# A transformer step of 32 sequences: GpSimd's work in another order, and score maxima cut into parts as upper halves

## The chip, the core and the metric

The kernel runs on one core of one Trainium2 chip. Five engines work side by side and meet at semaphores: TensorE (PE) for matrix products, VectorE (DVE), ScalarE (ACT) and GpSimd (POOL) for the work on vectors, SyncE (SP) for most transfers. The metric is the device time of one launch in microseconds, lower is better. Three runs of the kernel before took 605.0, 607.74 and 608.82 us, with 607.74 us as the median.

## The reference, cut to what matters

For each of 32 sequences of 256 tokens with 128 features, the reference takes windows of five tokens, which leaves 252 tokens, and then adds an attention and an expert layer:

```python
h = tok(x)                               # windows of 5 tokens @ W + b
h = h + attn(layernorm(h))               # attn normalises again, and adds its own input
h = h + ffn(layernorm(h))

def attn(x):
    xn = (x - mu) / sqrt(var + EPS) * gamma + beta
    q, k, v = split(xn @ w_qkv)          # 8 heads of 16
    a = softmax(where(causal, -inf, q @ k.T / 4))
    return (a @ v) @ w_out + b_out + x

def ffn(x):
    probs = softmax(x @ Wr + br)         # 8 experts
    e = argmax(probs)
    return max(probs) * (relu(x @ W1[e] + b1[e]) @ W2[e] + b2[e])
```

## The kernel before

There are two parts. The first handles one sequence after another, and is the part that the change touches. It scatters a record for every token into a bin of the token's expert in DRAM. The second reads 70 tiles of 128 records back, runs each through its expert, and scatters the results to the output.

The first part is a software pipeline over 39 steps. In step i, every engine works at several sequences at once: the convolution, the norm factors and the projection to queries and keys belong to sequence i; the natural scores and their maxima to sequence i-2 (n in the code); the transposed scores, their exponentials, the causal select and the first half of the products with the values to i-4 (b); the second half of those products, the output projection and the residual to i-5 (u); the router to i-6 (r); ranks, slots and the scatter to i-7 (q). Nothing plans this at run time. Each engine's program is written out by hand as `step(i)`: a loop over the heads 0 to 7, in which other work is put behind or in front of a head. An engine takes its instructions in that order and waits for semaphores with `wait`. Steps 0 to 9 and the last ones are written out, steps 10 to 29 are a loop of four steps a turn, in which a wait costs register instructions of its engine.

GpSimd's step is the list in `step` at L531. Eight times, `keep_causal` (L471, the instruction at L477) zeroes the part of the tile `P` above the diagonal once ScalarE has written the head's exponentials (L568). Between them stand: `norm_factor2` (L506: two small instructions, a power at L514, one product at L516) for the second layer norm, `norm_factors` (L480: three small instructions from L487 on, a power at L492, two small ones) for the token norm, `add_bias` (L502), and two calls of `scatter` (L527), one for each half of the sequence's tokens.

Who waits for GpSimd: VectorE's `normalise` (L806) needs the power of L492. TensorE transposes its result (L1029), ScalarE copies it (L579), TensorE projects to queries and keys (L1039), ScalarE copies these (L588, L593), and only then takes the exponential of head 7 (L568), which GpSimd's eighth select waits for. TensorE's `values(b, 0)` (L1086, L1089) stands behind head 5 and waits for the first four selects of the same step; the transpose of L1029 stands behind it, at head 6:

```python
if hd == 5 and b.live():
    values(b, 0)          # waits for sel_sb, the count of selects, at 4 of this sequence
```

ScalarE's `normalise2` (L638) waits for `norm_factor2`.

On VectorE, `row_max` (L742) leaves three negated maxima for each head and token. Behind the eighth head they are made into two, and each is cut into three bf16 parts whose sum is the f32 number (L750 to L768). TensorE transposes the parts (`max_transpose`, L1093, behind head 1 of the next step).

## Time and profile before

| | |
|---|---|
| median of three runs | 607.74 us |
| the profiled execution's own time | 606.83 us |
| its span | 605.1 us |
| first part of the kernel | to about 494 us |
| busy: PE, DVE, ACT, POOL | 483.5, 442.3, 358.9, 392.3 us |
| mean granted TensorE clock | 0.918 of full speed |

The page puts no engine above 80% of the span, so a busy share alone names no limit. In the middle of the first part the shares are higher: in the 13.70 us from 324.30 on, PE is busy for 12.44 us, DVE for 11.66, POOL for 10.13 and ACT for 9.79. The page's chain of work that ended last is made of GpSimd (23%), PE (20%), VectorE (12%), ScalarE (7%), and of time in which the profile shows no wait ("issue", 23%).

### The profile page before, as it was taken

The numbers are of one execution on the slowest core, as the hardware profiler recorded it, in microseconds if no ns is written. First come the engines' busy times: TensorE is split into PE (matmuls) and PEld (weight loads), VectorE is DVE, ScalarE is ACT, GpSimd is POOL, SyncE is SP. The second block draws the span as 40 slices with busy tenths as digits, with TensorE's granted clock in tenths as the row PEclk, the third lists the DMA queues.
The fourth block names the chain that finished last, engine by engine and source line by source line (L and its number), as shares of the span: only waits on it lengthen the run. The fifth ranks groups of instructions, "written<-read, shape, count | busy, mean of one in ns | idle before, by whom it ended". The sixth has DMA issues, their size and how long they took to land.

```text
span 605.1 us, 17544 instructions
## 1 busy us (share of the span) xinstructions
PE 483.5 (80%) x4393; PEld 400.7 (66%) x4393; DVE 442.3 (73%) x1685; ACT 358.9 (59%) x910; POOL 392.3 (65%) x766
## 2 busy tenths in 40 slices
PE   5788899898898899899889889999787517877660
PEld 4576787777777777777777777777564315666550
DVE  4666788888878888888887888888885444756650
ACT  1434677677676677667777677777766205544430
POOL 3213557776777776777777776677767423777774
PEclk9687999999999999999999999999999657877885
DMA  2333553533344433333344433333320035555530
GB/s 79 87 111 92 149 161 116 145 115 109 108 136 122 119 116 104 112 112 109 107 114 126 127 114 112 104 103 105 106 88 28 27 105 158 165 146 152 154 96 19
DMA packets 67456, 67.44 MB, mean 111 GB/s; under 512 B 35139, under 2 KB 58447, under 8 KB 67410
## 3 DMA queue, kind: packets, MB, share of 16 engines
q1 hardware_dynamic: 60498, 53.92, 32.0%
q0 software_dynamic: 6336, 12.47, 6.3%
q10 hardware_dynamic: 576, 0.53, 0.3%
q8 instruction: 19, 0.31, 0.2%
q14 instruction: 27, 0.22, 0.1%
HBM read 40.46 MB, written 26.48 MB: 111 GB/s over the span
## 4 chain that ended last, share of the span: by engine, by line
POOL 23%; issue 23%; PE 20%; DVE 12%; ACT 7%; DMA 7%; DVEq 2%; POOLq 2%; SPq 2%; ACTq 0%
PE ps L1039 6%; POOL rstd L492 5%; POOL rstd L514 4%; POOL P L477 4%; DMA out_dram<-y,tile_in 3%; ACT P L568 3%; PE ps L1019 3%; DVE z L806 2%; PE ps L1029 2%; DVEq L303 2%; PE ps L1127 2%; POOL base L502 2%; ACT qk L588 2%; POOL out_dram L553 2%; POOL bins L527 1%
## 5 line engine op out<-in xcount | busy, mean ns | idle before, releaser
L477 POOL TENSOR_SCALAR_AFFINE_SELECT P<-P 126x252 f32<-126x252 f32 x256 | 113.0, 453 | 80.8 <-ACT P L568 79.1
L742 DVE TENSOR_REDUCE nmax<-ps 126x3 f32<-126x378 f32 x256 | 137.7, 541 | 14.1 <-PE ps L1063 11.9
L568 ACT ACTIVATE P<-ps 126x378 f32<-126x378 f32 x256 | 121.0, 485 | 37.3 <-PE ps L1075 35.8
L553 POOL DMA_INDIRECT out_dram<-y,tile_in x70 | 69.9, 999 | 35.6 <-DVE y L982 18.0
L527 POOL DMA_INDIRECT bins<-rec,slot x64 | 69.3, 1082 | 29.9 <-issue 18.4
L1019 PE MATMUL ps<-tok_w_sb,xT 128*126 128x128 f32 x640 | 86.2, 285 | 1.4 <-DMA tok_b_sb<-in_L_tok_b_dram 1.4
L1019 PEld LDWEIGHTS ps<-tok_w_sb,xT 128*126 128x126 f32 x640 | 81.4, 202 | 2.0 <-DMA tok_b_sb<-in_L_tok_b_dram 1.8
L1073 PE MATMUL ps<-Q,K 99*126 99x252 bf16 x256 | 74.1, 290 | 0.6 <-ACT P L568 0.6
L1063 PE MATMUL ps<-causal,ident_bf 126*126 126x252 bf16 x256 | 70.5, 275 | 0.0
L1061 PE MATMUL ps<-K,Q 96*126 96x252 bf16 x256 | 70.3, 275 | 0.0
L1059 PE MATMUL ps<-K,Q 96*126 96x126 bf16 x256 | 58.2, 227 | 3.1 <-DMA K<-splits 1.6
L1075 PE MATMUL ps<-Q,K 99*126 99x126 bf16 x256 | 55.7, 218 | 0.0
L806 DVE TENSOR_SCALAR z<-h,mv,rstd 126x128 f32<-126x128 f32 x64 | 25.3, 405 | 41.4 <-POOL rstd L492 41.3
L1230 PE MATMUL ps<-tT,expert 128*128 128x128 f32 x140 | 37.9, 359 | 21.7 <-DVE expert L968 21.7
L1230 PEld LDWEIGHTS ps<-tT,expert 128*128 128x128 f32 x140 | 26.1, 232 | 29.5 <-DVE expert L968 26.0
L697 ACT ACTIVATE hidT<-ps,expert 128x128 f32<-128x128 f32 x70 | 25.8, 368 | 33.1 <-PE ps L1230 30.3
L968 DVE COPY expert<-experts 128x385 f32 x70 | 25.4, 367 | 26.0 <-issue 26.0
L1073 PEld LDWEIGHTS ps<-Q,K 99*126 99x126 bf16 x256 | 34.9, 136 | 14.2 <-issue 12.4
L1086 PE MATMUL ps<-P,V 126*32 126x252 f32 x512 | 42.7, 390 | 0.5 <-POOL P L477 0.4
L1059 PEld LDWEIGHTS ps<-K,Q 96*126 96x126 bf16 x256 | 34.7, 136 | 6.9 <-DMA K<-splits 3.0
L1075 PEld LDWEIGHTS ps<-Q,K 99*126 99x126 bf16 x256 | 35.2, 138 | 2.1
L514 POOL TENSOR_TENSOR rstd<-var_e,neg_half 126x2 f32<-126x2 f32 x32 | 34.2, 1069 | 2.7
(167 smaller groups left out, 1278.5 us busy)
## 6 DMA issues: line engine op xcount, KB each, us to landing
splits<-parts SPq DMA_DIRECT2D x96, 126.0 KB, 2.3
Q<-splits SPq DMA_DIRECT2D x96, 126.0 KB
K<-splits SPq DMA_DIRECT2D x96, 126.0 KB
tile_in<-bins SPq DMA_DIRECT2D x70, 129.0 KB, 2.1
xt<-in_x_dram SPq DMA_DIRECT2D x32, 128.0 KB, 2.5
out_dram<-y,tile_in POOLq DMA_INDIRECT x70, 2.2
experts<-in_L_ffn_W_dram SPq DMA_DIRECT2D x2, 512.0 KB
bins<-rec,slot POOLq DMA_INDIRECT x64, 3.3
```

The costliest lines, as they stand in the source:

```text
L477: g.affine_select(out=diag, in_=diag, compare_op=ALU.is_ge, fill=0.0, base=0, pattern=[[0, 2], [1, HALF]], channel_multiplier=-1).then_inc ...
L527: g.indirect_dma_start(bins, bass.IndirectOffsetOnAxis(ap=slot[0:HALF, c, n:n + 1], axis=0), rec[0:HALF, c, n, :], None, bounds_check=E * ...
L553: g.indirect_dma_start(out.rearrange("b t u -> (b t) u"), bass.IndirectOffsetOnAxis(ap=tile_in[:, t.r % RING, IDCOL:REC].bitcast(I32), axi ...
L568: a.activation(P[0:HALF, hd, :], ps[0:HALF, TRN + hd % 2, 0:TRI], ACT.Exp).then_inc(exp_sb, 1)
L742: v.tensor_reduce(nmax3[0:HALF, b.r % 2, hd, :], ps[0:HALF, NAT + hd % 2, 0:TRI].rearrange("p (c s) -> p c s", c=3), AX.X, ALU.max, negate ...
L1019: last = mm(ps[0:HALF, M1, n * D:(n + 1) * D], xT[:, b.r % 2, n * HALF + k:(n + 1) * HALF + k], tok_w_sb[:, k, :], start=(k == 0), stop=(k ...
L1059: mm(ps[0:HALF, bank, 0:HALF], Q[0:ROWS, c, hd, 0:HALF], K[0:ROWS, c, hd, 0:HALF], start=True, stop=False, skip_group_check=True)
L1061: mm(ps[0:HALF, bank, HALF:TRI], Q[0:ROWS, c, hd, HALF:T], K[0:ROWS, c, hd, :], start=False, stop=False, skip_group_check=True)
L1063: mm(bass_diag(ps[0:HALF, bank, 0:TRI]), ident_bf[0:HALF, 0:HALF], causal[0:HALF], start=False, stop=True, skip_group_check=True).then_inc ...
L1073: mm(ps[0:HALF, bank, 0:T], K[0:MROWS, c, hd, 0:HALF], Q[0:MROWS, c, hd, :], start=True, stop=True, skip_group_check=True)
L1075: mm(ps[0:HALF, bank, T:TRI], K[0:MROWS, c, hd, HALF:T], Q[0:MROWS, c, hd, HALF:T], start=False, stop=True, skip_group_check=True).then_in ...
L1230: mm(ps[:, 2 + c, 0:128], expert[:, b.r % 4, 0:D], tT[:, c, :], start=True, stop=True).then_inc(hid_ps, 1)
```

## The change

On GpSimd, the order inside a step changes: `norm_factors` goes ahead of the third select (it stood behind the fourth); `norm_factor2` goes from behind the first select to behind the eighth, ahead of `add_bias`, and works there on sequence u = i-5, one step earlier than before in the pipeline; both scatters go from behind the third and the sixth select to the end of the step. No GpSimd instruction is added or taken away.

On VectorE, the parts of the maxima stay f32 numbers in one tile, and a part is the upper half of such a number, read as bf16 in place by a view of every second 16 bits. So the copy of the first maximum (L750) and the two casts (L756, L764) go, and three instructions are left of six. They also stand earlier: all three ahead of `first_rest` (L781). The eight row maxima now write with a stride. TensorE's `max_transpose` reads the view of every second 16 bits.

```diff
--- before.py
+++ after.py
@@ -127,10 +127,7 @@
         Q = sb("Q", [128, 4, HEADS, T], BF16)
         K = sb("K", [128, 4, HEADS, T], BF16)
         V = sb("V", [128, 4, 2, HEADS, 32])
-        nmax3 = sb("nmax3", [128, 2, HEADS, 3])
-        nmax = sb("nmax", [128, 2, HEADS])
-        nmax_rest = sb("nmax_rest", [128, 2, HEADS])
-        nmax_parts = sb("nmax_parts", [128, 2, 2, PARTS, HEADS], BF16)
+        nmax = sb("nmax", [128, 2, 3, PARTS, HEADS])
         nmaxT = sb("nmaxT", [PARTS * HEADS, 2, T], BF16)
         P = sb("P", [128, HEADS, TRI])
         oT = sb("oT", [128, 2, T])
@@ -204,7 +201,7 @@
         third_out = [sem(f"third_out{n}") for n in range(2)]
         stack_in = [sem(f"stack_in{n}") for n in range(2)]
         nat_ps, max_sb = sem("nat_ps"), sem("max_sb")
-        nm_sb, nmp1, nmr1, nmp2, nmp3 = (sem(n) for n in ("nm_sb", "nmp1", "nmr1", "nmp2", "nmp3"))
+        nm_sb, nmp2, nmp3 = (sem(n) for n in ("nm_sb", "nmp2", "nmp3"))
         nmT_ps, nmT_sb = sem("nmT_ps"), sem("nmT_sb")
         max_in = [sem(f"max_in{n}") for n in range(2)]
         trn_ps, exp_sb, sel_sb, av_ps = sem("trn_ps"), sem("exp_sb"), sem("sel_sb"), sem("av_ps")
@@ -277,6 +274,10 @@
 
             return parts[:, c, 2 - n:4 + n:1 + 2 * n, :]
 
+        def upper(a):
+
+            return a.bitcast(BF16)[..., 1::2]
+
         def bass_diag(a):
 
             return bass.AP(a.tensor, a.offset, [list(a.ap[0]), [T, 2], [1, HALF]])
@@ -529,20 +530,20 @@
                                      oob_is_err=False).then_inc(scattered[b.r % 4], 16)
 
             def step(i):
-                b, r, q = i.lag(4), i.lag(6), i.lag(7)
+                b, u, q = i.lag(4), i.lag(5), i.lag(7)
                 for hd in range(HEADS):
+                    if hd == 2 and i.live():
+                        norm_factors(i)
                     if b.live():
                         keep_causal(b, hd)
-                    if hd == 0 and r.live():
-                        norm_factor2(r)
-                    if hd == 2 and q.live():
-                        scatter(q, 0)
-                    if hd == 3 and i.live():
-                        norm_factors(i)
-                    if hd == 5 and q.live():
-                        scatter(q, 1)
-                    if hd == 7 and i.live():
-                        add_bias(i)
+                    if hd == 7:
+                        if u.live():
+                            norm_factor2(u)
+                        if i.live():
+                            add_bias(i)
+                        if q.live():
+                            scatter(q, 0)
+                            scatter(q, 1)
 
             pipeline(pool, step)
 
@@ -739,33 +740,29 @@
             def row_max(b, hd):
 
                 wait(dve, nat_ps, b, per=HEADS, upto=hd + 1)
-                v.tensor_reduce(nmax3[0:HALF, b.r % 2, hd, :],
+                if hd == 0:
+                    wait(dve, nmT_ps, b.lag(2))
+                v.tensor_reduce(nmax[0:HALF, b.r % 2, :, 0, hd],
                                 ps[0:HALF, NAT + hd % 2, 0:TRI].rearrange("p (c s) -> p c s", c=3),
                                 AX.X, ALU.max, negate=True).then_inc(max_sb, 1)
 
 
-            def negate_max(b):
+            def second_max(b):
                 c = b.r % 2
                 wait(dve, max_sb, b, per=HEADS)
-                v.tensor_copy(nmax[0:HALF, 0, :], nmax3[0:HALF, c, :, 0])
-                v.tensor_tensor(nmax[0:HALF, 1, :], nmax3[0:HALF, c, :, 1], nmax3[0:HALF, c, :, 2], ALU.min).then_inc(nm_sb, 1)
-
-            def max_part0(b):
+                v.tensor_tensor(nmax[0:HALF, c, 1, 0, :], nmax[0:HALF, c, 1, 0, :], nmax[0:HALF, c, 2, 0, :],
+                                ALU.min).then_inc(nm_sb, 1)
+
+            def max_part1(b):
+                c = b.r % 2
                 wait(dve, nm_sb, b)
-                wait(dve, nmT_ps, b.lag(2))
-                v.tensor_copy(nmax_parts[0:HALF, b.r % 2, :, 0, :], nmax[0:HALF]).then_inc(nmp1, 1)
-
-            def max_rest(b):
-                wait(dve, nmp1, b)
-                v.tensor_tensor(nmax_rest[0:HALF], nmax[0:HALF], nmax_parts[0:HALF, b.r % 2, :, 0, :], ALU.subtract).then_inc(nmr1, 1)
-
-            def max_part1(b):
-                wait(dve, nmr1, b)
-                v.tensor_copy(nmax_parts[0:HALF, b.r % 2, :, 1, :], nmax_rest[0:HALF]).then_inc(nmp2, 1)
+                v.tensor_tensor(nmax[0:HALF, c, 0:2, 1, :], nmax[0:HALF, c, 0:2, 0, :], upper(nmax[0:HALF, c, 0:2, 0, :]),
+                                ALU.subtract).then_inc(nmp2, 1)
 
             def max_part2(b):
+                c = b.r % 2
                 wait(dve, nmp2, b)
-                v.tensor_tensor(nmax_parts[0:HALF, b.r % 2, :, 2, :], nmax_rest[0:HALF], nmax_parts[0:HALF, b.r % 2, :, 1, :],
+                v.tensor_tensor(nmax[0:HALF, c, 0:2, 2, :], nmax[0:HALF, c, 0:2, 1, :], upper(nmax[0:HALF, c, 0:2, 1, :]),
                                 ALU.subtract).then_inc(nmp3, 1)
 
             def third_parts(b):
@@ -924,9 +921,8 @@
                     v.memset(K[ROWS:MROWS, 2 * i.n:2 * i.n + 2], 1.0).then_inc(s_fill, 1)
                 turn((row_max, n, 5), (hits, r), (record_id, r))
                 turn((first_hit, r), (row_max, n, 6), (one_expert, r), (exp_sum, r))
-                turn((residual, u), (row_max, n, 7), (residual_stats, u), (negate_max, n), (residual_moments, u), (max_part0, n),
-                     (record_gate, r), (max_rest, n), (first_rest, i), (max_part1, n))
-                turn((max_part2, n))
+                turn((residual, u), (row_max, n, 7), (residual_stats, u), (second_max, n), (residual_moments, u), (max_part1, n),
+                     (record_gate, r), (max_part2, n), (first_rest, i))
 
             pipeline(dve, step)
 
@@ -1098,7 +1094,7 @@
                 wait(pe, nmT_sb, b.lag(1))
                 for n in range(2):
                     last = tp(ps[0:PARTS * HEADS, MID, n * HALF // 2:(n + 1) * HALF // 2].bitcast(BF16),
-                              nmax_parts[0:HALF, b.r % 2, n].rearrange("p s h -> p (s h)"), ident_bf[0:HALF, 0:HALF])
+                              upper(nmax[0:HALF, b.r % 2, n].rearrange("p s h -> p (s h)")), ident_bf[0:HALF, 0:HALF])
                 last.then_inc(nmT_ps, 1)
 
             def heads_transpose(b):
```

GpSimd's order from the first select of a step (step 9, written out) to the power of the token norm. P is the tile of exponentials, `bins` the DRAM bins of the scatter, the second var_e and rstd those of the token norm. Before:

```order
L477 AFFINE_SELECT P<-P 126x2x126 [waits exp_sb]
L511 TENSOR_SCALAR neg_m<-mv 126x2 [waits mv2_sb,z3_sb]
L512 TENSOR_SCALAR var_e<-mv 126x2
L514 TENSOR_TENSOR rstd<-var_e,neg_half 126x2 [waits pool_var2]
L516 TENSOR_TENSOR neg_mz<-neg_m,rstd 126x2 [waits pool_rstd2]
L477 AFFINE_SELECT P<-P 126x2x126 [waits exp_sb] x2
L527 DMA bins<-rec,slot 65664x258 [waits z3_sb,id_sb,slot_sb,gate_sb]
L477 AFFINE_SELECT P<-P 126x2x126 [waits exp_sb]
L487 TENSOR_SCALAR var_e<-mv 126x2 [waits base_part,mv_sb,z_sb]
L488 TENSOR_SCALAR neg_m<-mv 126x2
L489 TENSOR_SCALAR var_e<-mv 126x2
L492 TENSOR_TENSOR rstd<-var_e,neg_half 126x4 [waits pool_var]
```

The same engine in the changed kernel, from behind the eighth select of a step to the same power in the next step:

```order
L512 TENSOR_SCALAR neg_m<-mv 126x2 [waits mv2_sb,z3_sb]
L513 TENSOR_SCALAR var_e<-mv 126x2
L515 TENSOR_TENSOR rstd<-var_e,neg_half 126x2 [waits pool_var2]
L517 TENSOR_TENSOR neg_mz<-neg_m,rstd 126x2 [waits pool_rstd2]
L503 TENSOR_TENSOR base<-base_h,o_bias 126x256 [waits base_part]
L528 DMA bins<-rec,slot 65664x258 [waits z3_sb,id_sb,slot_sb,gate_sb]
L528 DMA bins<-rec,slot 65664x258
L478 AFFINE_SELECT P<-P 126x2x126 [waits exp_sb] x2
L488 TENSOR_SCALAR var_e<-mv 126x2 [waits base_part,mv_sb,z_sb]
L489 TENSOR_SCALAR neg_m<-mv 126x2
L490 TENSOR_SCALAR var_e<-mv 126x2
L493 TENSOR_TENSOR rstd<-var_e,neg_half 126x4 [waits pool_var]
```

Between the last select of one step and the token norm's power of the next there stood one scatter and four selects; there stand now two scatters and two selects, and the third and fourth select follow the power.

VectorE's order from behind the eighth row maximum's statistics to the end of a step. Before:

```order
L750 COPY nmax<-nmax 126x8
L751 TENSOR_TENSOR nmax<-nmax 126x8
L838 BN_AGGR mv<-stats 126x2
L839 BN_AGGR mv<-stats 126x2
L756 CAST nmax_parts<-nmax 126x2x8
L883 RECIPROCAL rec<-lsum 126x2
L760 TENSOR_TENSOR nmax_rest<-nmax,nmax_parts 126x16
L781 TENSOR_TENSOR rest<-qk,parts 128x504
L764 CAST nmax_parts<-nmax_rest 126x2x8
L768 TENSOR_TENSOR nmax_parts<-nmax_rest,nmax_parts 126x2x8
```

And in the changed kernel:

```order
L753 TENSOR_TENSOR nmax<-nmax 126x8
L835 BN_AGGR mv<-stats 126x2
L836 BN_AGGR mv<-stats 126x2
L759 TENSOR_TENSOR nmax<-nmax 126x2x8
L880 RECIPROCAL rec<-lsum 126x2
L765 TENSOR_TENSOR nmax<-nmax 126x2x8
L778 TENSOR_TENSOR rest<-qk,parts 128x504
```

The last instruction of the maxima now stands ahead of the subtraction of 504 columns, and the next row maximum follows that subtraction directly.

## Rows read from the trace of the kernel before

**Rows 1.** Timeline, POOL, token norm powers of steps 7 and 31 (start, us, engine, line, names).

```profile
98.42 1.04 POOL L492 TENSOR_TENSOR rstd<-var_e,neg_half 126x4 f32<-126x4 f32 x1
...
427.13 1.04 POOL L492 TENSOR_TENSOR rstd<-var_e,neg_half 126x4 f32<-126x4 f32 x1
```

**Rows 2.** Timeline, POOL, from one step's eighth select to the next one's (idle in brackets).

```profile
324.30 0.91 POOL L477 TENSOR_SCALAR_AFFINE_SELECT P<-P 126x252 f32<-126x252 f32 x1 [2.10 <-ACT P L568]
325.18 0.72 POOL L502 TENSOR_TENSOR base<-base_h,o_bias 126x256 f32 x1
...
326.23 0.19 POOL L511 TENSOR_SCALAR neg_m<-mv 126x2 f32<-126x2 f32 x1
...
328.19 0.76 POOL L477 TENSOR_SCALAR_AFFINE_SELECT P<-P 126x252 f32<-126x252 f32 x2
329.48 1.08 POOL L527 DMA_INDIRECT bins<-rec,slot  x1 [0.53 <-issue]
330.58 0.42 POOL L477 TENSOR_SCALAR_AFFINE_SELECT P<-P 126x252 f32<-126x252 f32 x1
331.09 0.19 POOL L487 TENSOR_SCALAR var_e<-mv 126x2 f32<-126x2 f32 x1
...
331.87 1.04 POOL L492 TENSOR_TENSOR rstd<-var_e,neg_half 126x4 f32<-126x4 f32 x1
...
333.30 0.76 POOL L477 TENSOR_SCALAR_AFFINE_SELECT P<-P 126x252 f32<-126x252 f32 x2
334.27 1.09 POOL L527 DMA_INDIRECT bins<-rec,slot  x1 [0.22 <-issue]
...
337.98 0.81 POOL L477 TENSOR_SCALAR_AFFINE_SELECT P<-P 126x252 f32<-126x252 f32 x1 [2.18 <-ACT P L568]
```

**Rows 3.** Timeline, PE, heads 5 to 7 of that step.

```profile
332.02 0.63 PE L1086 MATMUL ps<-P,V 126*32 126x252 f32 x8
...
333.19 0.27 PE L1063 MATMUL ps<-causal,ident_bf 126*126 126x252 bf16 x1
333.84 0.43 PE L1029 MATMUL ps<-ident,z 126*128 126x126 f32 x2 [0.38 <-DVE z L806]
...
334.73 0.69 PE L1039 MATMUL ps<-zT,w_q 128*128 128x252 f32 x2
```

**Rows 4.** Timeline, DVE, in the same step.

```profile
324.27 0.68 DVE L781 TENSOR_TENSOR rest<-qk,parts 128x504 f32<-128x504 f32 x1
...
325.86 0.54 DVE L742 TENSOR_REDUCE nmax<-ps 126x3 f32<-126x378 f32 x1
...
326.67 0.68 DVE L774 TENSOR_TENSOR parts<-rest,parts 128x504 bf16<-128x504 f32 x1
...
329.39 0.15 DVE L799 BATCH_NORM_AGGREGATE mv<-stats 126x2 f32<-126x6 f32 x1
...
332.95 0.35 DVE L806 TENSOR_SCALAR z<-h,mv,rstd 126x128 f32<-126x128 f32 x1 [1.30 <-POOL rstd L492]
```

**Rows 5.** Timeline, POOL, the second norm's power in step 33.

```profile
445.57 0.72 POOL L514 TENSOR_TENSOR rstd<-var_e,neg_half 126x2 f32<-126x2 f32 x1
```

**Rows 6.** Timeline, PE, three waits of over a microsecond.

```profile
25.42 0.68 PE L1029 MATMUL ps<-ident,z 126*128 126x126 f32 x2 [2.70 <-DVE z L806]
26.56 1.21 PE L1039 MATMUL ps<-zT,w_q 128*128 128x252 f32 x2 [0.46 <-ACT zT L579]
...
37.35 0.43 PE L1029 MATMUL ps<-ident,z 126*128 126x126 f32 x2 [1.28 <-DVE z L806]
...
455.46 0.23 PE L1100 MATMUL ps<-ident_bf,nmax_parts 126*24 126x126 bf16 x1 [1.26 <-DVE nmax_parts L768]
```

**Rows 7.** Windows: stretch, us; busy PE, PEld, DVE, ACT, POOL; clock; DMA share, GB/s.

```profile
24.30:31.00 6.70, 4.78 (x16) 3.52 (x17) 4.87 (x5) 2.72 (x7) 1.50 (x4) 0.50 0.44 129
...
37.90:41.20 3.30, 2.96 (x11) 2.52 (x12) 0.66 (x2) 1.90 (x6) 0.72 (x1) 0.50 0.37 109
```

**Rows 8.** Timeline, PE, the values' products at the low clock.

```profile
468.50 1.07 PE L1086 MATMUL ps<-P,V 126*32 126x252 f32 x8
```

## The prediction

> **What bounds the kernel now.** I read the busy shares first (no engine above 80% of the span), then the chain of waits, then the timeline of one middle step, engine by engine. The chain comes back in every step to the same loop, and the timeline shows why. From one eighth select to the next [rows 2] a step lasts 337.98 − 324.30 = 13.68 us. It falls into two stretches. In the first, GpSimd works without a break from its eighth select to the end of the token norm's power, at 331.87 + 1.04 = 332.91: 8.61 us. In the second, GpSimd's result makes a round through the other engines: VectorE had waited 1.30 us for it and normalises at once [rows 4], TensorE had waited 0.38 us and transposes at 333.84, projects at 334.73 [rows 3], ScalarE copies and takes the eighth exponential, and GpSimd, idle for 2.18 us, gets its eighth select at 337.98 [rows 2]. Both waits name the engine ahead in the loop, so the loop is closed, and any time added to it is added to each step. From the power of step 7 to that of step 31 there are 24 such steps, (427.13 − 98.42) / 24 = 13.70 us each [rows 1].
>
> One side wait matters later. The products with the values for heads 0 to 3 begin at 332.02 [rows 3], 7.72 us after the eighth select. They need the fourth select, which was done at 330.58 + 0.42 = 331.00 [rows 2], so GpSimd is a full microsecond early and the wait costs nothing.
>
> **The change, part 1: the order on GpSimd.** I lay the new order out from the eighth select, with starts and durations of [rows 2].
> - Eighth select until the next instruction: 325.18 − 324.30 = 0.88.
> - Second norm factors, start to the following instruction: 328.19 − 326.23 = 1.96, sum 2.84. Their input is there, since VectorE finishes it before the eighth select now.
> - Bias addition 0.72, sum 3.56.
> - First scatter with the gap in front of it 0.53 + 1.08, second 0.22 + 1.09: 2.92, sum 6.48. Their inputs are a step old or were ready long before.
> - Two selects: the first half of 0.76, the second with the waits behind it 331.09 − 330.58 = 0.51: 0.89, sum 7.37. The token moments are ready at 329.39 + 0.15, which is 5.24 after the select [rows 4], so they aren't waited for.
> - Three small instructions and the power: 332.91 − 331.09 = 1.82, sum 9.19, where it was 8.61. The first stretch grows by 0.58: a scatter has come in, two selects have gone out.
> - Third and fourth select: the factors take 333.30 − 331.09 = 2.21 from their start, so 7.37 + 2.21 = 9.58, and 0.76 for the two gives 10.34.
>
> The last line is what costs. TensorE's products for heads 0 to 3 now wait for selects that stand behind the norm factors; they can start at 10.4 instead of 7.72. Queued behind them on TensorE are the scores of head 6 and then the very transpose that carries the loop. From the products' start to where the transpose can be issued there are 1.3 us (332.02 to just behind the start of the last product of head 6 at 333.19 [rows 3]), so the transpose starts at 11.7, although its input is ready at about 10.1. From the transpose to the eighth select it is 337.98 − 333.84 = 4.14 as before. The new step lasts 11.7 + 4.14 = 15.84 us, **2.16 us more** than 13.68. Over 24 steps that is 52 us. The few steps before step 7 have no scatters yet but the same third and fourth selects; I take 1 us for each of three. At the far end, the step after the last norm factors still waits for its first four selects behind two scatters: 2 us. In the drain the second factors come a little earlier: −1 us. Together 56 us.
>
> Moving the scatters later delays only their landing, and nobody waits for a record before the second part; the record's buffer is used again four sequences later. SP's queue is not touched.
>
> **Part 2: the maxima on VectorE.** Three of six small instructions go, and the row maximum that starts at 325.86 could start when the subtraction is done, at 324.27 + 0.68 = 324.95 [rows 4]: 0.9 us earlier. VectorE is not in the first stretch, and idles 1.30 us in each step waiting for GpSimd. So I cost this at nothing, and cover is not even needed: it would pay only if the loop above went away. TensorE's transpose of the maxima may lose a wait of some tenths, which only makes TensorE arrive earlier at the products that wait for the selects.
>
> **Part 3: TensorE's clock.** TensorE still reaches those products at 7.72 us after the eighth select at the latest and can't start until 10.4: at least 2.7 us of wait in every step, where it had 0.38 for the transpose [rows 3]. After a wait of 2.70 us, at 25.42, the stretch from 24.30 to 31.00 has a granted clock of 0.50, that is 1.2 GHz instead of 2.4; after the wait of 1.28 us at 37.35 it is 0.50 from 37.90 to 41.20 [rows 6, 7]. One wait of 1.26 us, at 455.46, was followed by products at full speed (0.23 for the small one [rows 6]). Of the two short waits one was followed by a fall and one was not; the long one was, and the new wait is as long. I expect the clock to fall in most steps, just when TensorE is in the loop. The price: the products with the values take 1.07 instead of 0.63, the projection 1.21 instead of 0.69 [rows 3, 6, 8], a factor of 1.7 to 1.75. The TensorE work in the loop is 1.3 us to the transpose, 334.73 − 333.84 = 0.89 to the projection, and about 1.1 for its two halves: 3.3 us, which the factor turns into 5.7, so 2.4 us if the low clock covers all. The lower bound is nothing, if it doesn't fall. The two low stretches last 6.7 and 3.3 us, one longer than the 5.7 us, one about half of it, and they needn't begin with the products. I take 1.7 us for 25 steps: 42 us.
>
> The sum is 606.8 + 56 + 42 = **705 us**, against the profiled execution's own time of 606.83; the median of the runs is 0.9 higher, which changes nothing here.
>
> **A rule weighed.** Two pieces of the first stretch look blocked rather than long: the eighth select takes 0.91, another one 0.42 [rows 2], while VectorE's 504-column subtraction runs from 324.27 [rows 4]; and the second norm's power takes 0.72 where VectorE is quiet [rows 5], but its group here is 1.96 long with the other such subtraction at 326.67 in its midst. The sum above takes both at their blocked length, as the subtractions keep their places. The Trainium skill, SBUF — State Buffer, section Who interferes with whom, says that a VectorE instruction with two SBUF inputs and a GpSimd instruction that reads SBUF shut each other out, the later one waiting for the whole of the earlier, while one that only writes isn't held up. By that rule, subtractions that come to lie beside a scatter would block nothing, and that is rival C.
>
> **Rivals.**
> - **B, the selects wait but the clock holds**: 606.8 + 56 = 663 us. For it: the wait at 455.46. Against it: the new wait is more than twice as long. 20%.
> - **C, the blocks go**: the subtractions fall beside the scatters. The select gets 0.91 − 0.42 = 0.49 shorter and the power about 0.45, so the step is 14.9 instead of 15.84, TensorE's wait is still near 2 us; 24 × 1.2 + 4 gives 640 at full clock and about 670 with half of the clock's price. Against it: VectorE's subtraction follows ScalarE's copy, ahead of the eighth exponential, as before. 10%.
> - **D, faster**: the loop is not GpSimd's. If the gaps of 0.53 and 0.22 in front of scatters and the 0.88 behind the select are slack that closes once the order changes, and the fourth select is done before 7.7 us, then TensorE never waits for it, and what is left is VectorE's relief of 0.9 us a step: 606.8 − 24 × 0.9 = 585 us. It decides at 7.7 us; against it, the sum above without its gaps (0.53, 0.22 and the 0.46 that the eighth select takes beyond 0.42) is still 9.1, and the idle rows of VectorE and TensorE put GpSimd in the loop. 4%.
> - **E, nothing happens**, because what GpSimd loses ahead of the selects is won by the earlier second factors and the relief on VectorE: 602 to 612. 4%.
> - **A, the forecast**: 60%. The last 2% are for worse, both the full price of the clock and longer blocks: 735.
>
> **The numbers.** The point is A's, 705. Its own range goes from 685 (the clock falls in half of the steps) to 725 (2.4 us in each). B and C lie at 640 to 670. To leave out no more than 2 in 10 the range goes from 650 to 728. A change of under 1%, 6 us, can't be told from none in this kernel. Faster by more: 4%; within: 5%; slower: 91%.
>
> **What would show it.** In the new profile the eighth selects should be 15.5 to 18 us apart; the products with the values of head 0 (one of two in a step) should carry an idle time of 2 to 3 us released by GpSimd's select, where they had none; VectorE's wait for the token norm's power should vanish or shrink while TensorE's wait for the normalised tokens is gone; the granted clock of the middle should read 7 or 8 tenths instead of 9 or 10; the parts of the maxima should take about 0.17 us each. If the selects are 13.7 us or less apart, the sum for GpSimd is wrong; if they are 15.8 apart at a clock of 1.00, part 3 is.

## The result, and the profile after

Four runs of the changed kernel took 686.6 to 688.1 us, median 687.5 us, beside 606.95 us for the kernel before: a ratio of 1.133, 95% interval 1.129 to 1.137. It is slower by 80 us. The profiled execution took 686.64 us, with a span of 684.9 us and a granted clock of 0.872 of full speed (before: 605.1 us and 0.918).

From the page of the changed kernel, the span, the busy shares, the granted clock in 40 slices and three groups (line, engine, operation, busy us and mean ns, then the idle time just before and its releaser):

```profile
span 684.9 us, 17443 instructions
PE 510.9 (75%) x4393; PEld 432.2 (63%) x4393; DVE 420.3 (61%) x1589; ACT 356.4 (52%) x910; POOL 386.5 (56%) x766
...
PEclk9886899999999999998889999999999655998875
...
L478 POOL TENSOR_SCALAR_AFFINE_SELECT P<-P 126x252 f32<-126x252 f32 x256 | 109.7, 452 | 164.3 <-ACT P L569 163.9
L1082 PE MATMUL ps<-P,V 126*32 126x252 f32 x512 | 46.4, 419 | 76.0 <-POOL P L478 75.9
L803 DVE TENSOR_SCALAR z<-h,mv,rstd 126x128 f32<-126x128 f32 x64 | 25.1, 403 | 52.5 <-POOL rstd L493 52.5
```

The work hardly changed: VectorE has 22 us less of it, GpSimd 6 us less, TensorE 27 us more, and TensorE's instruction count is the same, so its matmuls got slower. VectorE waits for the token norm's power for 52.5 us in all, where it waited 41.4. The second group is the new wait: the products with the values stand 76 us behind GpSimd's select. In [rows 3] the same product had no idle time.

One step of the changed kernel on GpSimd, from an eighth select to the next (timeline: start, us, engine, line, operation, names, count, idle time before in brackets):

```profile
344.82 0.88 POOL L478 TENSOR_SCALAR_AFFINE_SELECT P<-P 126x252 f32<-126x252 f32 x1 [4.42 <-ACT P L569]
...
346.20 0.69 POOL L515 TENSOR_TENSOR rstd<-var_e,neg_half 126x2 f32<-126x2 f32 x1
...
348.29 1.09 POOL L528 DMA_INDIRECT bins<-rec,slot  x1 [0.41 <-DVE slot L900]
349.69 0.99 POOL L528 DMA_INDIRECT bins<-rec,slot  x1 [0.30 <-DVE mv L796]
350.70 0.76 POOL L478 TENSOR_SCALAR_AFFINE_SELECT P<-P 126x252 f32<-126x252 f32 x2
...
352.32 1.04 POOL L493 TENSOR_TENSOR rstd<-var_e,neg_half 126x4 f32<-126x4 f32 x1
...
353.85 1.46 POOL L478 TENSOR_SCALAR_AFFINE_SELECT P<-P 126x252 f32<-126x252 f32 x4
...
361.13 0.40 POOL L478 TENSOR_SCALAR_AFFINE_SELECT P<-P 126x252 f32<-126x252 f32 x1 [4.14 <-ACT P L569]
```

TensorE in the same step:

```profile
354.74 0.63 PE L1082 MATMUL ps<-P,V 126*32 126x252 f32 x8 [2.44 <-POOL P L478]
...
356.02 0.40 PE L1025 MATMUL ps<-ident,z 126*128 126x126 f32 x2
356.23 1.04 PE L1123 MATMUL ps<-w_out_sb,cT 128*126 128x128 f32 x4
357.06 1.09 PE L1035 MATMUL ps<-zT,w_q 128*128 128x252 f32 x2
```

The power ends at 353.36, 8.54 us after the eighth select: as early as before [rows 2]. VectorE, which had waited for it, has the first half of the normalised tokens ready at 353.84 (timeline of DVE):

```profile
353.49 0.35 DVE L803 TENSOR_SCALAR z<-h,mv,rstd 126x128 f32<-126x128 f32 x1 [1.63 <-POOL rstd L493]
```

But the transpose that carries them starts only at 356.02, because the products in front of it in TensorE's program waited until 354.74 for the fourth select. That is the lost time. The clock falls behind that wait. In the windows of this stretch (stretch, us; busy PE, PEld, DVE, ACT, POOL; clock; DMA share, GB/s) the second one is all at half the clock:

```profile
352.40:356.30 3.90, 1.56 (x24) 1.28 (x25) 2.15 (x10) 0.67 (x2) 2.83 (x7) 0.99 0.44 131
356.50:359.50 3.00, 3.00 (x13) 2.56 (x13) 1.11 (x4) 1.72 (x6) 0.40 (x1) 0.50 0.00 0
359.50:362.00 2.50, 2.50 (x28) 2.50 (x27) 2.07 (x10) 1.74 (x5) 0.87 (x2) 0.97 0.14 43
```

And two whole steps, from power to power, the first with such a fall and the second without:

```profile
352.32:368.61 16.29, 13.34 (x126) 11.75 (x126) 11.05 (x42) 9.49 (x25) 9.71 (x22) 0.90 0.30 88
368.61:384.24 15.63, 12.23 (x128) 10.45 (x126) 10.79 (x42) 10.21 (x26) 10.00 (x21) 1.00 0.38 114
```

From the power of step 7 at 104.44 to that of step 31 at 499.84 a step takes 16.47 us on average, where it took 13.70 [rows 1]. Nineteen of the 24 steps read 0.89 or 0.90 and average 16.7 us; five read 1.00 and average 15.6 us. The 24 steps account for 66.7 us of the 79.8 us of span, what lies ahead of and behind them for 13.1 us.

### The profile page after: what moved, and what is told of

The parts are those of the page before. It is cut to its first block, busy times and chain, and to the rows that moved or that the text cites. A ratio compares the mean times of both kernels' runs of the same rounds, so it can differ in the third digit from the quotient of the medians.

```text
span 684.9 us, 17443 instructions
## 1 busy us (share of the span) xinstructions
PE 510.9 (75%) x4393; PEld 432.2 (63%) x4393; DVE 420.3 (61%) x1589; ACT 356.4 (52%) x910; POOL 386.5 (56%) x766
## 4 chain that ended last, share of the span: by engine, by line
PE 38%; POOL 20%; issue 16%; DVE 11%; ACT 5%; DMA 4%; DVEq 2%; SPq 1%; POOLq 1%; ACTq 0%
PE ps L1015 8%; PE ps L1035 6%; POOL P L478 5%; PE ps L1082 5%; POOL rstd L493 5%; POOL bins L528 4%; PE ps L1069 3%; PE ps L1123 3%; PE ps L1085 2%; DMA out_dram<-y,tile_in 2%; PE ps L1059 2%; PE ps L1057 2%; ACT P L569 2%; DVE nmax L745 2%; POOL out_dram L554 2%
## 5 line engine op out<-in xcount | busy, mean ns | idle before, releaser
L478 POOL TENSOR_SCALAR_AFFINE_SELECT P<-P 126x252 f32<-126x252 f32 x256 | 109.7, 452 | 164.3 <-ACT P L569 163.9
L1082 PE MATMUL ps<-P,V 126*32 126x252 f32 x512 | 46.4, 419 | 76.0 <-POOL P L478 75.9
L528 POOL DMA_INDIRECT bins<-rec,slot x64 | 66.9, 1045 | 24.0 <-issue 11.1
L1069 PE MATMUL ps<-Q,K 99*126 99x252 bf16 x256 | 78.4, 307 | 0.9 <-ACT P L569 0.9
L1059 PE MATMUL ps<-causal,ident_bf 126*126 126x252 bf16 x256 | 73.9, 289 | 0.0
L1057 PE MATMUL ps<-K,Q 96*126 96x252 bf16 x256 | 73.7, 288 | 0.0
L1082 PEld LDWEIGHTS ps<-P,V 126*32 126x32 f32 x512 | 13.0, 111 | 83.1 <-issue 82.2
L1071 PE MATMUL ps<-Q,K 99*126 99x126 bf16 x256 | 58.5, 229 | 0.0
L803 DVE TENSOR_SCALAR z<-h,mv,rstd 126x128 f32<-126x128 f32 x64 | 25.1, 403 | 52.5 <-POOL rstd L493 52.5
L1069 PEld LDWEIGHTS ps<-Q,K 99*126 99x126 bf16 x256 | 37.3, 146 | 17.6 <-issue 15.0
L589 ACT ACTIVATE qk<-ps,qk_bias 128x252 f32<-128x252 f32 x64 | 26.6, 467 | 25.5 <-PE ps L1035 25.5
L1071 PEld LDWEIGHTS ps<-Q,K 99*126 99x126 bf16 x256 | 38.1, 149 | 2.7 <-issue 1.0
```

The lines of the kernel that those rows point to most:

```text
L478: g.affine_select(out=diag, in_=diag, compare_op=ALU.is_ge, fill=0.0, base=0, pattern=[[0, 2], [1, HALF]], channel_multiplier=-1).then_inc ...
L528: g.indirect_dma_start(bins, bass.IndirectOffsetOnAxis(ap=slot[0:HALF, c, n:n + 1], axis=0), rec[0:HALF, c, n, :], None, bounds_check=E * ...
L1057: mm(ps[0:HALF, bank, HALF:TRI], Q[0:ROWS, c, hd, HALF:T], K[0:ROWS, c, hd, :], start=False, stop=False, skip_group_check=True)
L1059: mm(bass_diag(ps[0:HALF, bank, 0:TRI]), ident_bf[0:HALF, 0:HALF], causal[0:HALF], start=False, stop=True, skip_group_check=True).then_inc ...
L1069: mm(ps[0:HALF, bank, 0:T], K[0:MROWS, c, hd, 0:HALF], Q[0:MROWS, c, hd, :], start=True, stop=True, skip_group_check=True)
L1071: mm(ps[0:HALF, bank, T:TRI], K[0:MROWS, c, hd, HALF:T], Q[0:MROWS, c, hd, HALF:T], start=False, stop=True, skip_group_check=True).then_in ...
```

## The experiments

"Step" is the mean of the 24 steps between the powers of steps 7 and 31, "low" the number of them whose granted clock reads 0.89 to 0.91 instead of 1.00. Each ratio is against the kernel before as run beside that row, with medians from 605.5 to 607.8 us; so compare rows by their ratios where a few microseconds matter. In the diffs, nested conditions stand on one line.

| kernel | median us | ratio, 95% interval | step us | low |
|---|---|---|---|---|
| before | 607 | 1 | 13.70 | 0 |
| the change | 687.5 | 1.133 [1.129, 1.137] | 16.47 | 19 |
| e1, new order, old maxima | 678.8 | 1.120 [1.117, 1.123] | 16.18 | 17 |
| e2, old order, new maxima | 604.8 | 0.999 [0.997, 1.001] | 13.70 | 0 |
| e3, token factors behind the fourth select | 636.9 | 1.051 [1.047, 1.054] | 14.92 | 6 |
| e4, values' products behind the projection | 613.5 | 1.013 [1.010, 1.017] | 14.10 | 0 |
| e5, TensorE kept busy in the wait | 659.4 | 1.089 [1.086, 1.092] | 15.58 | 0 |
| e6, before, scatters last | 688.1 | 1.136 [1.133, 1.139] | 16.55 | 20 |
| e7, before, token factors early | 697.3 | 1.152 [1.148, 1.154] | 17.08 | 24 |
| e8, before, second factors last | 598.5 | 0.986 [0.983, 0.988] | 13.44 | 0 |
| e9, the change, thirds later | 685.2 | 1.126 [1.122, 1.130] | 16.45 | 19 |
| f1, the change, scatters in the middle | 579.1 | 0.956 [0.954, 0.959] | 12.64 | 0 |
| f3, before, scatters in the middle | 594.7 | 0.979 [0.977, 0.982] | 13.06 | 0 |
| f4, f1 with the old maxima | 584.1 | 0.961 [0.959, 0.964] | 12.68 | 0 |

### e1 and e2: which of the two parts costs

e1 is the kernel before with the new list on GpSimd; e2 is the changed kernel with the old list. The lists are those of the diff:

```diff
 e1, GpSimd's step (VectorE as before)
+                    if hd == 2 and i.live():
+                        norm_factors(i)
...
-                    if hd == 2 and q.live():
-                        scatter(q, 0)
...
+                            scatter(q, 0)
+                            scatter(q, 1)
```

> The kernel before with the new order on GpSimd alone; the maxima are cut into parts as before. Theory (the loop through GpSimd's third and fourth select and TensorE's products sets the step): nearly the whole loss comes from the order, so 685 to 690 us, as the changed kernel (687.5). Rival (the upper halves cost something, by the strided writes of the maxima or TensorE's view of every second 16 bits): well below 680.

> The changed kernel with GpSimd's old order: only the maxima are cut as upper halves. Theory: VectorE idled 1.3 us a step ahead of the normalisation and is not in the loop, so 604 to 608 us, no difference from before (607). Rival (VectorE's relief of 0.9 us a step pays): 585 to 595. Second rival (it costs): over 612.

The order alone gives 678.8 us, the maxima alone 604.8 us. So the order is what costs, and the maxima by themselves are worth nothing. But on top of the new order the new maxima cost another 1.3%, some 8 us, where nothing was expected: e1 came out below the 685 to 690 us of its theory. e9 takes that up.

VectorE's relief leaves GpSimd's stretch (from the eighth select of a step to the end of the token norm's power) as long as it was, but not its parts. In the steps shown VectorE's second subtraction of 504 columns starts 1.54 us behind the eighth select in e2 (325.25) and 2.37 us behind it before [rows 2 and 4]. The power of the second factors is now free, 0.72 us in all 24 steps, where it averaged 1.15; but the second select, which lasted 0.38 us from its start to the next instruction's, lasts 0.89 on average. The stretch is 8.64 us against 8.63. From POOL and DVE of e2:

```profile
326.79 0.93 POOL L478 TENSOR_SCALAR_AFFINE_SELECT P<-P 126x252 f32<-126x252 f32 x1
...
326.79 0.67 DVE L771 TENSOR_TENSOR parts<-rest,parts 128x504 bf16<-128x504 f32 x1
```

### e4: the wait taken off the transpose

On TensorE, the products with the values of heads 0 to 3 go behind the projection, so the loop's transpose no longer stands behind them:

```diff
-                    if hd == 5 and b.live():
-                        values(b, 0)
...
                             project_qk(i)
+                        if b.live():
+                            values(b, 0)
```

> The changed kernel, GpSimd's order untouched, but TensorE issues the products with the values of heads 0 to 3 behind the projection to queries and keys, so that the transpose of the normalised tokens is no longer queued behind them. Theory: the loop falls back to GpSimd's stretch, 369.65 - 361.13 = 8.5 us, plus 0.93 to the transpose and 4.14 back to the eighth select, 13.6 us a step, TensorE no longer idles long enough to lose its clock, and the time is 602 to 615 us. Rival (the step is longer because GpSimd's own stretch is longer): it stays over 650.

613.5 us, at full clock in all 24 steps. GpSimd keeps its new order, and 74 us of the 80 are gone. The fourth select still stands behind the power; what made it dear was which instruction stood behind its waiter. The step is 14.10, 0.4 us over the kernel before, and half a microsecond more than expected. These 0.4 us are not the price of the late select: GpSimd's stretch averages 9.04 us here and 8.63 in the kernel before. Part of it is a wait for the statistics of the second norm at its start, which the change has not got:

```profile
357.35 0.64 POOL L512 TENSOR_SCALAR neg_m<-mv 126x2 f32<-126x2 f32 x1 [0.55 <-DVE mv L836]
```

TensorE's transpose waits for the normalised tokens in 23 of the 24 steps, by 1.18 to 1.50 us, and none of these waits is followed by a fall of the clock:

```profile
352.33 0.43 PE L1025 MATMUL ps<-ident,z 126*128 126x126 f32 x2 [1.24 <-DVE z L803]
```

### e5: what the clock is worth

36 small bf16 products stand on TensorE ahead of the waiting ones, into an unused piece of PSUM, so that TensorE works through most of the wait:

```diff
+                    if hd == 5 and b.live() and i.live():
+                        wait(pe, h_sb, i)
+                        if r.live():
+                            wait(pe, lg_sb, r)
+                        for _ in range(36):
+                            mm(ps[0:HALF, M1, 256:256 + HALF], ident_bf[0:HALF, 0:HALF], ones_bf[0:HALF], ...)
```

> The changed kernel with 36 small bf16 products of TensorE (126 x 126, their result is read by nobody) in front of the products with the values of heads 0 to 3, where TensorE waits 2.2 to 3.0 us for GpSimd. Theory (the low clock behind this wait costs about 1 us in 19 of 24 steps): the granted clock of the middle goes back to 1.00 and the time falls by 15 to 25 us, to 662 to 672 us; the step is 15.6 us. Rival (the longer steps come from GpSimd's blocked instructions, not from the clock): within 5 us of 687.

659.4 us: 28 us less than the changed kernel and a little below what was expected, by work that is of no use. The timeline of PE shows a wait of 0.95 us where there were over 2:

```profile
365.36 2.23 PE L1204 MATMUL ps<-ones_bf,ident_bf 126*126 126x126 bf16 x36
...
368.54 0.63 PE L1082 MATMUL ps<-P,V 126*32 126x252 f32 x8 [0.95 <-POOL P L478]
```

No step has a low clock. The step is 15.58 us: that is the change without its clock, 1.88 us a step and 45 us in 24 steps, with what the maxima's timing adds to the new order in it. Against it, the clock costs the changed kernel 16.47 − 15.58 = 0.89 us a step, 21 us, and outside the 24 steps another 6 us.

### e3, e6 and e7: one piece of the order at a time

e3 is the changed kernel with the token factors behind the fourth select again, so that products and transpose wait for nothing but the sum of GpSimd's instructions:

```diff
-                    if hd == 2 and i.live():
-                        norm_factors(i)
                     if b.live():
                         keep_causal(b, hd)
+                    if hd == 3 and i.live():
+                        norm_factors(i)
```

> The changed kernel with one thing undone: the token norm factors stand behind the fourth select again; both scatters and the second factors stay at the end of the step. Loop theory: the fourth select is done 7.4 to 7.9 us after the eighth and TensorE hardly waits for it, the power ends 0.76 us later than in the changed kernel (9.3 to 9.8), the step is 14.2 to 14.8 us at a clock of 1.00, and the time is 618 to 632 us. Rival (the scatters at the end are the cost, not the selects): over 650.

636.9 us, 5 us above what was expected. The stretch averages 9.56 us, nearly 1 us more than in the kernel before, and TensorE's transpose waits for the normalised tokens instead of the products for the select, by 1.13 to 1.34 us in 23 of 24 steps. In six steps that is followed by a low clock. e4 had waits as long without a fall, so the length of a wait doesn't settle whether the clock falls; what does, these runs leave open.

e6 is the kernel before with nothing changed but both scatters at the end of the step:

```diff
-                    if hd == 2 and q.live():
-                        scatter(q, 0)
...
-                    if hd == 5 and q.live():
-                        scatter(q, 1)
...
                         if hd == 7 and i.live():
                             add_bias(i)
+                        if q.live():
+                            scatter(q, 0)
+                            scatter(q, 1)
```

> The kernel before with only the two scatters moved to the end of the step. Loop theory: the stretch from the eighth select to the power takes in the second scatter (0.30 + 0.99 us) and loses nothing, so the step is 14.7 to 15.0 us, TensorE waits for the power and not for the fourth select, and the time is 628 to 640 us. Rival (only the place of the norm factors matters): 605 to 612.

688.1 us, 48 us above the top of what was expected, with the second factors still behind the first select. The timelines of POOL, ACT and PE show a second loop that the argument had not looked at:

```profile
335.14 0.89 POOL L477 TENSOR_SCALAR_AFFINE_SELECT P<-P 126x252 f32<-126x252 f32 x1 [3.04 <-ACT P L571]
...
336.94 1.09 POOL L527 DMA_INDIRECT bins<-rec,slot  x1 [0.21 <-issue]
338.34 0.99 POOL L527 DMA_INDIRECT bins<-rec,slot  x1 [0.30 <-issue]
...
341.05 0.19 POOL L516 TENSOR_TENSOR neg_mz<-neg_m,rstd 126x2 f32<-126x2 f32 x1
```

```profile
341.28 0.88 ACT L641 ACTIVATE rec<-rec,neg_mz,rstd 126x128 f32<-126x128 f32 x2 [2.15 <-POOL neg_mz L516]
342.07 0.35 ACT L605 COPY V<-ps 126x256 f32<-126x256 f32 x1
...
342.67 0.41 PE L1141 MATMUL ps<-ident,rec 126*128 126x126 f32 x2 [2.75 <-ACT V L605]
```

The second factors, now behind two scatters, are ready 6 us after the eighth select. ScalarE stands still for 2.15 us at its second normalisation, and TensorE for 2.75 us behind that. Behind it the clock falls: 20 of the 24 steps read 0.90 or 0.91 and last 16.8 us on average, the four others, which only the edge of a low stretch touches (0.96 to 0.98), 15.3. The change has this cured: it moves the second factors ahead of the scatters. e3 shows it. It is e6 with that move added (and with the new maxima, which by themselves are worth nothing), and takes 636.9 instead of 688.1 us. So the two moves belong together, and the sum of what e6 and e7 lose, 83 and 92 us, says nothing about the whole, which loses 80.

e7 is the kernel before with only the token factors ahead of the third select:

```diff
+                    if hd == 2 and i.live():
+                        norm_factors(i)
                     if b.live():
                         keep_causal(b, hd)
...
-                    if hd == 3 and i.live():
-                        norm_factors(i)
```

> The kernel before with only the token norm factors moved ahead of the third select; a scatter still stands behind that select. Loop theory: the power ends at about 7.1 us after the eighth select (it was 8.6), but the fourth select comes at 9.9, TensorE waits about 2.2 us for it and loses its clock in part: 15.3 to 16.4 us a step, 643 to 675 us. Rival (what counts is when the power is done): faster than before, 585 to 595.

697.3 us, the slowest, and 22 us above the top of what was expected: the clock falls in all 24 steps, and the step of 17.08 us is longer than the 15.3 to 16.4 of the theory. The fourth select has the factors and a scatter between itself and the second, and the factors are now so early that GpSimd waits for their input. From POOL and PE:

```profile
342.25 0.19 POOL L487 TENSOR_SCALAR var_e<-mv 126x2 f32<-126x2 f32 x1 [1.18 <-DVE mv L804]
...
345.40 1.09 POOL L527 DMA_INDIRECT bins<-rec,slot  x1 [0.56 <-issue]
346.52 1.11 POOL L477 TENSOR_SCALAR_AFFINE_SELECT P<-P 126x252 f32<-126x252 f32 x3
```

```profile
347.08 0.63 PE L1091 MATMUL ps<-P,V 126*32 126x252 f32 x8 [2.50 <-POOL P L477]
```

The wait of 2.50 us for the select is the same one as in the change, and the cost of moving the factors ahead of the selects shows without the scatters' move.

### e8: the second factors at the end, alone

```diff
-                    if hd == 0 and r.live():
-                        norm_factor2(r)
...
+                        if u.live():
+                            norm_factor2(u)
                         if i.live():
                             add_bias(i)
```

> The kernel before with one part of the change alone: the second norm factors move from behind the first select of a step to the step's end, ahead of the bias addition, and act on the sequence whose values are then ready. Both scatters and the token-norm factors keep their places. By the loop theory the sum of GpSimd's stretch from the eighth select to the end of the token-norm power is unchanged (the same instructions stand in it), so 602 to 608 us, a step of 13.7 us. By the rival, that the second factors' place has a price of its own (a wait for the values' side that GpSimd takes at its end, or a later delivery to ScalarE), the time moves by more than 1%: 611 us or more, or 600 or less.

598.5 us, 1.5% less than before: the rival, that this place has a price of its own. The step shrinks by 0.26 us, and so does GpSimd's stretch, from 8.63 to 8.37 us on average. The timeline of POOL shows where:

```profile
361.88 0.72 POOL L514 TENSOR_TENSOR rstd<-var_e,neg_half 126x2 f32<-126x2 f32 x1
362.69 0.42 POOL L516 TENSOR_TENSOR neg_mz<-neg_m,rstd 126x2 f32<-126x2 f32 x1
```

The power takes 0.72 us in each of 24 steps, where it averaged 1.15: it now starts half a microsecond ahead of VectorE's second subtraction of 504 columns (361.88 and 362.38). The small product behind it takes up a part of that, 0.41 on average instead of 0.19. The same instructions, in another order, have another sum.

### e9: why the maxima cost on top of the new order

The changed kernel, with VectorE's second subtraction of 504 columns (`third_parts`, L771, two SBUF inputs; the expectation below calls it a maximum) behind the second row maximum instead of ahead of it:

```diff
-                turn((row_max, n, 0), (positions, q), (own_position, q), (third_parts, j))
-                turn((slot_sum, q), (row_max, n, 1), (slot_number, q))
+                turn((row_max, n, 0), (positions, q), (own_position, q))
+                turn((slot_sum, q), (row_max, n, 1), (slot_number, q), (third_parts, j))
```

> The changed kernel with VectorE's 504-column maximum of two SBUF inputs (the thirds) moved behind the second row maximum, so that it falls beside GpSimd's scatters and no longer beside the second factors' power. It tests why the old maxima on the new order gave 678.8 us and the new ones 687.5. By the theory that this instruction and the power shut each other out, the power takes 0.7 us each time instead of 0.7 to 1.2, the GpSimd stretch goes from 8.71 us to about 8.4 us, and the time to 677 to 683 us. By the rival, that the meeting has no part in it, the time stays at 684 to 690 us. If the later thirds delay VectorE's own chain it is above 690 us.

685.2 us and a step of 16.45: no gain that can be told from none. But the rows show that the theory's premise holds and its sum does not. POOL and DVE of the changed kernel:

```profile
377.61 1.21 POOL L515 TENSOR_TENSOR rstd<-var_e,neg_half 126x2 f32<-126x2 f32 x1
378.90 0.20 POOL L517 TENSOR_TENSOR neg_mz<-neg_m,rstd 126x2 f32<-126x2 f32 x1
...
377.59 0.68 DVE L771 TENSOR_TENSOR parts<-rest,parts 128x504 bf16<-128x504 f32 x1
```

and of e9:

```profile
376.52 0.69 POOL L515 TENSOR_TENSOR rstd<-var_e,neg_half 126x2 f32<-126x2 f32 x1
377.30 0.69 POOL L517 TENSOR_TENSOR neg_mz<-neg_m,rstd 126x2 f32<-126x2 f32 x1
...
377.25 0.68 DVE L771 TENSOR_TENSOR parts<-rest,parts 128x504 bf16<-128x504 f32 x1
```

In the change both start together (377.61 and 377.59) and the power takes 0.5 us more. In e9 the power is free, and the small product that follows it starts 0.05 us behind the thirds and takes 0.69 instead of 0.20: it is held for the same half microsecond. The block was moved by one instruction, to another that reads SBUF, not beside the scatters. In e1, where casts of the old maxima make the thirds still start at another point, the power is free too, and the small product is held in part, for 0.25 us:

```profile
372.79 0.69 POOL L514 TENSOR_TENSOR rstd<-var_e,neg_half 126x2 f32<-126x2 f32 x1
373.56 0.45 POOL L516 TENSOR_TENSOR neg_mz<-neg_m,rstd 126x2 f32<-126x2 f32 x1
...
373.28 0.68 DVE L774 TENSOR_TENSOR parts<-rest,parts 128x504 bf16<-128x504 f32 x1
```

Over the 24 steps the stretch from eighth select to the power's end averages 8.64 us in e1, 8.81 in the change and 8.77 in e9. The 0.17 us between e1 and the change explain 4 of the 7 us by which the 24 steps of e1 are shorter. Two more steps at full clock in e1, at 1.05 us each, explain another 2. Power and product together take 1.14 us on average in e1, 1.25 in the change and 1.32 in e9; the eighth select takes 0.77, 0.82 and 0.79. So the rows point to the maxima's timing, through the block, as the larger part of their cost. That is argued from the rows: the one run made to test it, e9, moved the block and did not remove it.

This agrees with the Trainium skill, SBUF — State Buffer, section Who interferes with whom: a VectorE instruction with two SBUF inputs and a GpSimd instruction that reads SBUF shut each other out. The rows give it 0.5 us for each full meeting here.

### f1, f3 and f4: a faster order

In the change, [rows 2] and the runs above, each scatter in GpSimd's stretch lengthens the loop. GpSimd's idle time is elsewhere: it waits for exponentials behind the sixth select. f1 puts both scatters there and the token factors behind the fourth select, so the values' products don't wait for them, and keeps the second factors and the maxima of the change:

```diff
 f1, against the change
-                    if hd == 2 and i.live():
-                        norm_factors(i)
                     if b.live():
                         keep_causal(b, hd)
+                    if hd == 3 and i.live():
+                        norm_factors(i)
+                    if hd == 5 and q.live():
+                        scatter(q, 0)
+                        scatter(q, 1)
...
-                        if q.live():
-                            scatter(q, 0)
-                            scatter(q, 1)
```

> A version meant to be faster than both: the changed kernel with the factors behind the fourth select and both scatters behind the sixth, where GpSimd idles over 2 us for the last exponentials. Loop theory: the stretch loses both scatters, the power ends near 7.2 us after the eighth select, and the loop would take 12.2 us; TensorE's own work is 12.3, so 12.5 to 13.2 us a step and 583 to 597 us. Rival (the scatters delay the eighth select instead): 605 or more.

579.1 us, ratio 0.956: faster than both kernels, and 4 us below what was expected. The timeline of POOL:

```profile
343.00 0.81 POOL L478 TENSOR_SCALAR_AFFINE_SELECT P<-P 126x252 f32<-126x252 f32 x1 [0.95 <-ACT P L572]
...
344.31 1.27 POOL L515 TENSOR_TENSOR rstd<-var_e,neg_half 126x2 f32<-126x2 f32 x1
...
349.39 1.02 POOL L493 TENSOR_TENSOR rstd<-var_e,neg_half 126x4 f32<-126x4 f32 x1
...
352.04 1.09 POOL L528 DMA_INDIRECT bins<-rec,slot  x1 [0.48 <-issue]
353.43 0.99 POOL L528 DMA_INDIRECT bins<-rec,slot  x1 [0.30 <-issue]
...
355.50 0.89 POOL L478 TENSOR_SCALAR_AFFINE_SELECT P<-P 126x252 f32<-126x252 f32 x1 [0.65 <-ACT P L572]
```

The stretch is 350.41 − 343.00 = 7.41 us instead of 8.61, and the rest, from the power's end to the next eighth select, 5.09 where it was 5.07. It is the same loop with a shorter first part. The idle time ahead of the eighth select, 2.18 us before, is now 0.65, filled by the scatters.

f3 makes the scatters' move alone, on the kernel before:

```diff
-                    if hd == 2 and q.live():
-                        scatter(q, 0)
...
-                    if hd == 5 and q.live():
-                        scatter(q, 1)
+                    if hd == 5 and q.live():
+                        scatter(q, 0)
+                        scatter(q, 1)
```

> The kernel before with both scatters moved behind the sixth select, nothing else: the token-norm factors, the second factors and the maxima stay as they were. If the gain of the kernel with the scatters in the middle (579.1 us) is the scatters leaving GpSimd's stretch between the eighth select and the token-norm power, most of it is here too: 578 to 592 us, a step of 12.7 to 13.1 us. By the rival, that the gain needs the second factors behind the eighth select and the token-norm factors behind the fourth, it stays near 600 us.

594.7 us, between the two theories: the scatters' move alone gives 2.1% of f1's 4.4%. In f3 GpSimd has to wait inside its stretch, since the fourth exponential isn't there yet, and the power is blocked in full:

```profile
354.58 1.18 POOL L514 TENSOR_TENSOR rstd<-var_e,neg_half 126x2 f32<-126x2 f32 x1
...
357.74 0.40 POOL L477 TENSOR_SCALAR_AFFINE_SELECT P<-P 126x252 f32<-126x252 f32 x1 [0.98 <-ACT P L572]
```

In f1 that wait is 0.45 us. GpSimd comes to its fourth select equally late in both, 4.7 us behind the eighth; the exponential comes earlier in f1. There the second factors are ready sooner, and ScalarE's second normalisation, which stands in front of that exponential, starts 3.43 us behind the eighth select without a wait instead of 3.99 us behind it.

f4 is f1 with VectorE's maxima of the kernel before.

```diff
 f4, against f1: the six instructions of the kernel before
-                turn((residual, u), (row_max, n, 7), (residual_stats, u), (second_max, n), ...
+                turn((residual, u), (row_max, n, 7), (residual_stats, u), (negate_max, n), ...
```

> The kernel with the scatters in the middle (579.1 us), with the maxima taken as in the kernel before. It asks whether the relief of VectorE pays once GpSimd's stretch is short. By the loop theory VectorE's maxima lie beside GpSimd's selects and are off the loop: 573 to 585 us, within 1% of 579. By the rival, that VectorE is the next bound when GpSimd's stretch is short, its work adds to the step: 588 us or more.

584.1 us, a step of 12.68 against 12.64. Between the two ratios, 0.956 and 0.961, lies half a per cent, and their intervals overlap at the edge; whether the relief of VectorE is worth anything here stays open, and it is not a bound of the loop even at 12.6 us a step. f4 is also f3 with the second factors moved to the end of the step: from 0.979 to 0.961, so that move is worth 1.8% here, a little more than its 1.5% alone (e8).

## Why the prediction was right, and where its steps missed

- **The main mechanism held.** The products of heads 0 to 3 wait 2.2 to 3.0 us for the fourth select in 23 of the 24 steps, and the loop's transpose starts behind them: 9.92 and 1.28 us in the step above, forecast 10.4 and 1.3. Without the wait in front of the transpose (e4) the time is 613 us.
- **The order's price was put a little high.** 2.16 us a step were forecast, and 1.88 measured at full clock (e5), what the maxima add included: 45 us instead of 52.
- **GpSimd's sum of 9.19 was too long**; the stretch is 8.4 to 9.1 us. The gap ahead of the first scatter was taken as 0.53 and is 0.21 to 0.65, on average 0.34 (here the wait for a slot number is in it, so it isn't a fixed cost of the scatter), and the blocks were taken at full length in each step. The power took about 0.7 us in 9 of the 24 steps, as in the step above, and 1.2 in the others; the eighth select took 0.40 in two of them, as at the end of the step above, and 0.8 to 0.9 in the others. That is rival C in a part of the steps, where it was weighed as whole or nothing.
- **The clock falls, as forecast, but costs half.** 1.7 us were taken for each of 25 steps, 42 us. Measured are 21 us in the 24 steps and 27 to 28 in all (e5). The term of the sum that failed is how much of the loop's TensorE work the low stretch covers. 1.7 us are 70% of the full price of 2.4, which has the 1.3 us from products to transpose in it. The low stretch begins behind the transpose: the products still take 0.63 us and the transpose 0.40, then the output projection 1.04 instead of 0.60, and the projections 1.09 and 1.05 instead of 0.69 and 0.59. It lasts a little over 3 us. And 5 of 24 steps have none at all. So a step reads 0.89 or 0.90, and the middle of the page mostly 9 tenths, where 7 or 8 were named as the sign.
- **Outside the 24 steps** 4 us were forecast and 13.1 measured. e5 has 7.4 of them at a clock that does not fall, so some 6 belong to the clock, and the order's share was about 3 us too small. The steps before step 7 are 6 us longer in sum, where 3 were forecast. What each of them pays was not taken apart.
- **The maxima at nothing**: right by themselves (e2), wrong together with the order (e1 against the change, 8 us). The prediction asked only whether VectorE is late. What the edit does besides is to move VectorE's next subtraction onto another instruction of GpSimd (e2, e9).
- **One sign was wrong**: VectorE's wait for the token norm's power did not shrink. It is 52.5 us over the kernel, 11 us more than before, and 1.63 us at 353.49, longer than in [rows 4]. VectorE waits on GpSimd in a step that another engine has made longer; it was taken as the measure of who is late, which it isn't. The other half of the sign held: the transpose at 356.02 has no idle time of its own.
- **The misses add up to the whole difference**: order −7, clock −14 (42 taken, 28 found), the order's share outside the 24 steps +3, together −18; 705 us came out 17.5 above 687.5.

Of the rivals, B (663 us) is what e5 builds, at 659. D, that the loop is not GpSimd's, is refuted by f1: with 1.20 us less in GpSimd's stretch that step is 355.50 − 343.00 = 12.50 us long, 1.18 less than the 13.68 of [rows 2].

## What to carry to other kernels

In a loop over in-order engines, ask of each moved instruction who waits for it and what is queued behind that waiter: here the new order cost 0.4 us a step, all of it GpSimd's longer stretch, when only their own products stood behind the late selects (e4), and 1.9 us when the loop's transpose did (e5). Then put work that nobody waits for, like these scatters, where its engine is idle, not simply at the end of a step, and measure moves together where one cures the harm of the other. A wait of TensorE ahead of the chain that sets the step can be paid twice, as itself and in the clock, and a shift of work on VectorE can change GpSimd's durations though no dependence joins them.

## What the runs showed of the hardware

- After a wait of 2.44 us TensorE's clock stayed at 2.4 GHz for the first 1.5 us of work and then was at 1.2 GHz for a little over 3 us (windows above), although TensorE was busy all through that stretch.
- The length of the wait alone does not tell whether the clock falls. In the change 19 of 23 waits of 2.2 to 3.0 us were followed by a fall, and one of 2.88 us was not. Waits of 1.1 to 1.3 us were followed by a fall in 6 of 24 steps in e3, waits of 1.2 to 1.5 us in none of 24 in e4, waits of up to 0.97 us in none of 24 in e5.
- Filling 2.2 us of a wait with useless small products made the whole kernel 28 us faster.
- GpSimd's instructions on 126 x 2 numbers take 0.69 to 1.27 us (the power) or 0.19 to 0.69 us (the product); in the rows of the change and of e9 the long ones run beside VectorE's second subtraction of 504 columns. Another timing of VectorE moved the half microsecond onto a neighbour and left the sum of the stretch where it was (e2, e9); moving GpSimd's own instructions took 0.26 us out of it (e8).
